# Second batch of an attention and gate kernel: its value projections one group later, its normalisation spread over the first group

## The diff under test

The second batch's four chunks start in the last step ahead of the first group and are spread over its eight units. None of its values are projected in the first group; the second and third group have six half tiles each, the fourth four. Its queries are projected at the end of the second group instead of the first, and stacked in the third. The first two chunks of the third batch are loaded at units 8 and 10 and not 2 and 4. In the steps before the first group, the turn of the output weight's maximum goes from step 3 to 4, and in the last one the row maxima's copy goes ahead of the second batch's chunks.

```diff
@@ -87,10 +87,17 @@
 
 THIRD_STATS_AT, THIRD_LATER, THIRD_CHUNKS_AT = (6, 7, 11, 12), 10, (19, 21, 27, 29)
 
-SECOND_AT = {-2: (("center", 0), ("scale", 0), ("center", 1), ("center", 3)),
-             -1: (("chunk_high", 0), ("scale", 1), ("remainder", 0), ("center", 2)),
-             0: (("chunk_high", 1), ("scale", 2), ("remainder", 1), ("scale", 3)), 1: (("chunk_high", 2), ("remainder", 2)),
-             2: (("chunk_high", 3),), 3: (("remainder", 3), ("fill_ones", None))}
+SECOND_AT = {-1: (("center", 0), ("center", 1)), 0: (("scale", 0),), 1: (("chunk_high", 0), ("scale", 1)),
+             2: (("remainder", 0), ("chunk_high", 1)), 3: (("center", 2), ("center", 3)),
+             4: (("remainder", 1), ("scale", 2)), 5: (("chunk_high", 2), ("scale", 3)),
+             6: (("remainder", 2), ("chunk_high", 3)), 7: (("remainder", 3), ("fill_ones", None))}
+SECOND_LOADS_AT = (8, 10)
+SECOND_VALUES_AT = {}
+for _g, _first, _parts in ((1, 0, (3, 4, 4, 5, 6, 7)), (2, 3, (3, 4, 4, 5, 6, 7)), (3, 6, (3, 4, 5, 6))):
+    for _k, _u in enumerate(_parts):
+        SECOND_VALUES_AT.setdefault((_g, _u), []).append((_first + _k // 2, _k % 2))
+SECOND_VALUES_LOW_AT = {(1, 5): 0, (1, 6): 1, (2, 0): 2, (2, 5): 3, (2, 6): 4, (3, 0): 5, (3, 5): 6, (3, 7): 7}
+SECOND_STACK_QUERIES_AT = ((2, 0), (2, 4))
 
 ENDING = {(7, 0): (("load_ff", 0),), (6, 0): (("load_ff", 1),), (6, 5): (("load_ff", 2),), (5, 2): (("load_ff", 3),),
           (4, 0): (("load_ff", 4),), (4, 2): tuple(("load_x2", b) for b in range(B - 2)),
@@ -125,7 +132,8 @@
         put(later + MOMENTS_IN_AT, "moments_in", b)
         for e, first in enumerate(chunks):
 
-            put(start + (LOAD_FIRST_AT[e] if e < 2 else chunks[e - 2] + LOAD_AFTER), "load_chunk", b, e)
+            first_loads = SECOND_LOADS_AT if b == 2 else LOAD_FIRST_AT
+            put(start + (first_loads[e] if e < 2 else chunks[e - 2] + LOAD_AFTER), "load_chunk", b, e)
             for after, stage in CHUNK_STAGES:
                 put(start + first + after, stage, b, e)
     return at
@@ -236,9 +244,8 @@
             add("first_pieces")
         if t == 2:
             add("weight_tops", 3)
-        if t == 3:
+        if t == 4:
             add("weight_turn", 3)
-        if t == 4:
             add("weight_scale", 3)
             add("weight_high", 3)
             add("weight_low", 3)
@@ -246,9 +253,9 @@
             add("max_chunk", 0, k)
         if t == 6:
             add("max_parts", 0)
-        second_batch(t - TT)
         if t == TT - 1:
             add("max_rows", 0)
+        second_batch(t - TT)
     add("values_low", 0, TT - 1)
 
     later = normalisation()
@@ -283,11 +290,14 @@
             if n + 2 < GROUPS:
                 for half, part in KEYS_AT.get(u, ())[0 if u else 1:]:
                     add("keys", n + 2, half, part)
-            if b + 1 < B:
+            if b == 0:
+                for t, part in SECOND_VALUES_AT.get((g, u), ()):
+                    add("values_in", 1, t, part)
+            elif b + 1 < B:
                 for k, part in VALUES_AT.get(u, ()):
                     add("values_in", b + 1, 2 * g + k, part)
-                if (g, u) == (0, 7):
-                    add("queries", b + 1)
+            if (g, u) == (0 if b else 1, 7) and b + 1 < B:
+                add("queries", b + 1)
             for step in maxima[1:]:
                 add(*step)
 
@@ -295,12 +305,15 @@
                 add("keys_low", n + 2, u // 2)
                 if u == 3:
                     a_unit_later(n, u, "keys_low_stack", n + 2)
-            if u in (5, 7) and b + 1 < B:
+            if b == 0 and (g, u) in SECOND_VALUES_LOW_AT:
+                add("values_low", 1, SECOND_VALUES_LOW_AT[g, u])
+            if b and u in (5, 7) and b + 1 < B:
                 add("values_low", b + 1, 2 * g + u // 6)
-            if (g, u) == (1, 0) and b + 1 < B:
+            if (g, u) == (1 if b else 2, 0) and b + 1 < B:
                 add("queries_low", b + 1)
-            if (g, u) in STACK_QUERIES_AT and b + 1 < B:
-                add("queries_stack", b + 1, STACK_QUERIES_AT.index((g, u)))
+            stack_at = STACK_QUERIES_AT if b else SECOND_STACK_QUERIES_AT
+            if (g, u) in stack_at and b + 1 < B:
+                add("queries_stack", b + 1, stack_at.index((g, u)))
             for stage, at in TAIL.items():
                 if b and (g, u) == at:
                     add(stage, b - 1)
```

## The computation

```python
# query (8, 1024, 512); H = 16 heads of D = 32
def attn(query, key, value, in_proj_weight, out_proj_weight):
    qkv = einsum('bte,fe->btf', query, in_proj_weight).reshape(b, t, 3, H, D)
    q, k, v = ...                      # q / sqrt(D)
    scores = where(causal, einsum('bhqd,bhkd->bhqk', q, k), -inf)
    out = einsum('bhqk,bhkd->bhqd', softmax(scores), v)
    return einsum('bte,fe->btf', out.reshape(b, t, e), out_proj_weight)

x = L0_attn_query
x = x + attn(layernorm(x), key, value, in_proj_weight, out_proj_weight)
# ffn: a scan of a gated state over the first axis (8 steps), then
#      tanh(x @ wo.T + c_final @ uo.T + bo)
x = x + ffn(layernorm(x), wf, uf, bf, wi, ui, bi, wc, uc, bc, wo, uo, bo, in_c)
```

## Baseline

| what | value |
|---|---|
| time, median of 3 (range) | 815.76 us (815.32 to 817.58) |
| the profiled execution: time, span of the slowest core | 817.16 us, 815.2 us |
| spans of the 8 cores | 804.8 to 815.2 us |
| TensorE (PE) busy | 750.7 us, 92% of the span |
| VectorE (DVE) busy | 533.9 us, 65% |
| ScalarE (ACT) busy | 465.5 us, 57% |
| GpSimd (POOL) busy | 380.0 us, 47% |
| share of the chain that ended last | PE 62%, DVE 14%, issue 6%, POOL 4%, ACT 4%, DMA 4% |

### Its profile

The page is one execution under the profiler, slowest core; times in us unless marked ns, Lnnn a source line. Parts: engine busy times, 40 slices in busy tenths (PEclk is TensorE's granted clock), DMA queues, the critical chain, the costliest instruction groups (busy, mean ns, idle before and its releaser), DMA issues.

```text
span 815.2 us, 21274 instructions; the slowest of 8 cores (804.8 to 815.2 us)
## 1 busy us (share of the span) xinstructions
PE 750.7 (92%) x8327; PEld 474.6 (58%) x8327; DVE 533.9 (65%) x1249; ACT 465.5 (57%) x947; POOL 380.0 (47%) x371
## 2 busy tenths in 40 slices
PE   8998898889999999989989998999999889999991
PEld 3443554454555556545545554565555589999990
DVE  6889767767785877678677858765564534443447
ACT  3725566556665767567667756776755752322223
POOL 5148346756773855567476737743433320000002
PEclk9998999999999999989999999999999999999997
DMA  8754556663666457566747574545864320300002
GB/s 260 238 136 138 167 129 188 181 202 103 219 179 190 139 155 216 166 180 186 227 115 210 136 210 121 150 130 155 256 196 109 115 113 15 131 2 3 3 2 103
DMA packets 74658, 119.71 MB, mean 147 GB/s; under 512 B 26176, under 2 KB 37440, under 8 KB 72512
## 3 DMA queue, kind: packets, MB, share of 16 engines
q1 hardware_dynamic: 67072, 110.10, 44.7%
q10 hardware_dynamic: 7488, 8.27, 4.0%
HBM read 75.28 MB, written 14.74 MB: 110 GB/s over the span
## 4 chain that ended last, share of the span: by engine, by line
PE 62%; DVE 14%; issue 6%; POOL 4%; ACT 4%; DMA 4%; SPq 2%; ACTq 2%; DVEq 0%; POOLq 0%
PE ps L854 48%; PE ps L1020 5%; PE ps L1000 3%; PE ps L971 2%; DVE xt L1538 2%; SPq L719 2%; PE ps L965 2%; POOL pt L1404 2%; DVE normed L1641 2%; DVE kstage L1557 1%; ACTq L1223 1%; PE ps L865 1%; POOL xt L1387 1%; DVE unmaxed L1584 1%; DMA v<-in_w_att 1%
## 5 line engine op out<-in xcount | busy, mean ns | idle before, releaser
L1404 POOL TENSOR_TENSOR pt<-p,pt 128x512 f16<-128x512 f32 (+7 forms) x256 | 209.1, 823 | 229.3 <-ACT p L1205 228.4
L854 PE MATMUL ps<-xn,w_in 128*128 128x512 f16 (+1 forms) x1152 | 211.4, 329 | 0.5 <-DVE xn L1478 0.5
L854 PE MATMUL ps<-w_in,xn 128*128 128x512 f16 x768 | 189.0, 385 | 2.3 <-POOL xn L1397 2.0
L1202 ACT ACTIVATE pt<-ps,exp_scale 128x512 f16<-128x512 f32 (+7 forms) x256 | 128.0, 500 | 65.6 <-PE ps L1002 59.0
L1205 ACT ACTIVATE p<-ps,exp_scale 128x512 f32<-128x512 f32 (+7 forms) x256 | 129.0, 504 | 10.3 <-POOL pt L1404 10.1
L1588 DVE CUSTOM_DVE_ANT_0 unmaxed<-ps,mask_q,mx_from 128x512 bf16<-128x512 f32 x128 | 93.9, 749 | 58.7 <-PE ps L971 56.8
L854 PEld LDWEIGHTS ps<-xn,w_in 128*128 128x128 f16 x1152 | 88.1, 98 | 73.7 <-issue 9.0
L1020 PEld LDWEIGHTS ps<-v,pt 128*128 128x128 f16 x2048 | 93.3, 98 | 51.0 <-issue 7.6
L854 PEld LDWEIGHTS ps<-w_in,xn 128*128 128x128 f16 x768 | 73.3, 98 | 79.6 <-issue 4.9
L1020 PE MATMUL ps<-v,pt 128*128 128x65 f16 x2048 | 105.7, 194 | 4.4 <-POOL pt L1404 3.1
L1000 PE MATMUL ps<-qs,ks 128*128 128x128 f16 (+7 forms) x1024 | 78.8, 197 | 9.4 <-ACT qs L1188 8.1
(11 more groups left out here) (141 smaller groups left out, 998.6 us busy)
## 6 DMA issues: line engine op xcount, KB each, us to landing
ks<-kstage SPq DMA_DIRECT2D x264, 64.0 KB, 2.1
piece<-in_w_ff SPq DMA_DIRECT2D x64, 256.0 KB, 4.4
xt<-in_x_t SPq DMA_DIRECT2D x26, 512.0 KB, 4.9
xs<-in_x_nat SPq DMA_DIRECT2D x24, 512.0 KB, 5.7
ff_dram<-piece_parts SPq DMA_DIRECT2D x32, 256.0 KB, 4.3
ks<-kstage ACTq DMA_DIRECT2D x120, 64.0 KB, 2.2
moments<-moments_dram SPq DMA_DIRECT2D x7, 1024.0 KB, 7.8
pt<-in_x_nat SPq DMA_DIRECT2D x8, 512.0 KB, 10.3
```

The lines of the kernel that those rows point to most:

```text
L854: last = nc.tensor.matmul(out, lhs(x, e), rhs(y, e), start=start and e == 0 and k == 0, stop=stop and e == EC - 1 and k == len(PASSES) - 1 ...
L1202: nc.scalar.activation(pt_v[:, u, 0, :, u * OWN:NQ], bank, ACT.Exp, scale=exp_scale[:, 0:1])
L1404: nc.gpsimd.tensor_tensor(pt_v[:, u, 1, :, u * OWN:NQ], p32[:, count % 2, :, 0:NQ - u * OWN], pt_v[:, u, 0, :, u * OWN:NQ], ALU.subtract). ...
```

## Timing with the edit

The edit hardly moved the run time (-0.33%).

The kernel after takes 813.93 us (median of 20 runs), against 816.22 us of the kernel before in the same comparison. The ratio is 0.9967, with a 95% interval of 0.9957 to 0.9977: 0.33% faster, about 2.3 to 2.7 us. The ratio leaves out executions in which half of the cores showed a lower granted clock and a longer span; the medians are of all 20.

What follows compares the result with a forecast made beforehand. The limit moves between engines, VectorE pacing the first group and TensorE busy later; 5.5 - 5.4 in the second group, 3.4 - 2.6 in the third and about 1 us of small gaps gain 2 us: 813.8 us, range 809.5 to 817.5.

Steps and rivals of the forecast that it cites:

- Lead at the second group: First group: TensorE work leaves and VectorE is spared two values remainders, so the second group starts 5 to 6 us earlier.
- VectorE as the pace: From the centring at 67.71 us to the next group's row maxima at 94.27 us, VectorE hardly rests and sets the pace.
- 8 us of TensorE work leaving: First group: four half tiles of values at about 1.3 us each and the queries, 2.84 us, leave TensorE.
- only spread, not removed: First group: VectorE's work on the second batch's chunks is spread over later steps and not removed.
- Cost in the second group: Two half tiles (2.6 us) and the queries (2.8 us) come back; with little idle time, 5.4 us eat the lead.
- The third group was forecast to start about when it did: Start of the third group: the second group's 5.4 us eat the lead, so it starts about when it did.
- Third group: TensorE is idle 3.4 us from 130 us, at GpSimd's moments wait; two added half tiles fill 2.6 us of it.
- The hole ahead of the last chunk of the third batch: The later TensorE hole, 2.6 us from 150 to 160 us, stays.
- The way to the other side: Strongest slower case: first group's 0.66 clock runs into the second, queries' stacking delays moments' load; 818 us; slower overall 0.22.
- The stacking of the queries: In the slower case, the queries' stacking, now just ahead of the load of the moments, delays that load.
- the forecast 2 us: The third batch's moments' load, now behind the queries' stacking and not the store, leaves about 2 us earlier.
- small gaps: A term of the sum: about 1 us of small gaps is filled.

## Looking back

### Why the prediction was right, and which of its steps were wrong

**The measured cause.** The kernel is faster because the normalisation of the second batch is spread over the first group, while the TensorE work that needs it has left that group. Before, two bounds stood one behind the other in the first group: VectorE's work with the second batch's chunks among the row maxima, 26.64 us from one group's maxima to the next on core 0, and TensorE work that needs the chunks, 8 us in all (four half tiles of values, six matmuls of 128x512 each, at 1.3 us, and the queries, 2.84 us), of which three half tiles and the queries stood behind the last chunk and ahead of the next group's start. Moving the values and queries to groups in which TensorE is busy nearly all the time uncovers VectorE's stretch but is repaid: with this move alone core 0 reached the second group 6.3 us earlier, its second group was 6.0 us longer, and the kernel took 830.71 us against 831.53, no difference within that chip's spread. What pays is the spreading of the chunks on top of it. With the chunks back in their old places and all else changed, VectorE's stretch was 25.50 to 25.53 us on the eight cores; with them spread it is 20.91 to 20.93. The whole kernel shows it too: on the chip of these runs the mean span of cores 0 to 3, whose clock stayed high, was 812.5 us before, 813.2 with the values' move alone, 812.5 with the copy and the turn moved alone, 813.9 with all but the spreading, and 808.6 with the whole change and 20 matmuls added that nobody reads. 10.09 us of lead less 5.85 in the second group and 1.87 in the third leave 2.37 us, and the kernel is 2.3 us faster in the medians (ratio 0.9967).

**Why spreading shortens VectorE's work** that it doesn't remove: bunched, the chunks' operations met those of GpSimd. On core 0 of the kernel before, the multiplication of a chunk that takes 1.21 us unhindered took 3.25 us at 69.10 us. GpSimd's subtraction, 2.35 us unhindered, ran from 67.95 to 71.28 us; it stretched to 3.33 us behind VectorE's own subtraction, which ended at 69.07, and VectorE's multiplication ended at 72.35, 1.1 us behind GpSimd's end. The Trainium skill, page "SBUF — State Buffer", section "Who interferes with whom", says that a VectorE instruction with two inputs in SBUF and a GpSimd instruction that reads SBUF exclude each other, and that the later one is blocked for the whole of the earlier. By that rule each starts its own duration about where the other ends, and the trace agrees: 69.07 + 2.35 and 71.28 + 1.21 are within 0.2 us of the ends. With the chunks put back they took VectorE 17.4 us ahead of the maxima, and spread they take 12.8 on seven cores (12.4 on core 0). Of the 4.5 us between, 1.2 are one remainder that now lies behind the maxima; the other 3.3 are waits that are gone.

**Lead at the second group, forecast 5 to 6 us: 10.1.** The direction and both ingredients were right, VectorE as the pace and 8 us of TensorE work leaving. The term was mis-sized. It took VectorE's durations as fixed ("only spread, not removed"), and the spreading cut 4.6 us of VectorE's stretch. And it did not count that the turn of the maxima, the matmul that transposes them for the next group, stood in TensorE's queue 3.8 us behind the maxima themselves, nor that VectorE's stretch began 1.1 us earlier.

**Cost in the second group, forecast 5.4 us: 5.85.** Right in size: two half tiles and the queries, and a few tenths for the clock.

**The third group was forecast to start about when it did: it started 4.2 us earlier**, as the lead was larger than the second group's cost.

**Third group, forecast 3.4 us idle, 2.6 filled, 0.8 gained: 1.9 lost.** This step was wrong. The idle time was read from the profiled core, where GpSimd waited 4.67 us for the moments (the factors of the third batch's normalisation) and the third group was 19.8 us long. On the seven others that wait was 1.31 to 2.93 us and the group 17.0 to 18.1 us, and with only the copy and the turn moved core 0 itself waited 1.68 us and its third group took 16.9. The second group of the kernel before, 16.85 us on all eight cores, shows a group with hardly a wait; by that the third, 17.8 us in the mean, had about 0.9 us to fill and not 3.4 (an estimate). After, it is 19.3 to 20.1 on all, and 2.6 us of added work cost 1.9 in the mean.

**The hole ahead of the last chunk of the third batch, forecast to stay: it stayed** (on core 0 TensorE was busy for 7.37 of 10 us before, 7.61 after, and GpSimd waited for the load 4.62 us before, 4.39 after). It may be the better place for the work: with one tile moved from the second to the fourth group the sixth group began 2.5 us earlier than with the whole change, and the kernel took 812.8 us against 818.1 of the kernel before, a ratio of 0.9942 (0.9916 to 0.9968); that interval overlaps the whole change's.

**The way to the other side, a low clock into the second group: half of it happened.** The granted clock was 0.50 from 80 to 90 us, the lower of its two levels, and the second group's first projection took 2.72 us on every core instead of 1.46, the next one 1.46 to 2.45. The first one's 1.3 us hardly reached the group's length: with the 20 added matmuls it was 21.83 us on a core with 1.46 us and 21.98 on one with 2.72. The second one's did: the group took 22.12 us on the core with 1.46 and 22.99 on the one with 2.45. The stacking of the queries did not delay the moments: they left at 116.74 us and not 122.75 on core 0, which is 5.3 us behind the third group's start and not 7.2, near the forecast 2 us.

The sum, 2 us gained, was near the measured 2.3 by luck, since its errors cancelled: 4.6 us too little lead, against 0.5 us too little cost in the second group, 2.7 us misjudged in the third, and about 1 us of small gaps that no run shows. The forecast of the time says less for the reasoning behind it than it seems.

The start of the first group came 5.5 us earlier, which the forecast left out, and it is worth next to nothing by itself: with the copy and the turn moved alone, the first group began at 67.91 us and not 73.47 on core 0, and the second at 98.38 and not 98.72, because TensorE then waited 7.59 us for VectorE.

### What to carry to other kernels

Moving work off a stage where one engine waits to a stage where that engine is busy gives the time back; look for the holes in all cores and in more than one execution, not in the profiled core alone, and put the work there. When VectorE and GpSimd both work on SBUF in one stretch, try to place their operations so that they alternate with other work: bunched, they lengthened each other here, and a move that changed no work shortened the chain by 4.6 us, 3.3 of it in waits and 1.2 in one operation that left the chain. A start that comes earlier counts only if the engine that ends the stage starts earlier too.

### What the runs showed of the hardware

- The same VectorE multiplication, 128x1024 in float32, took 1.21 to 3.25 us depending on what GpSimd did at the time; GpSimd's subtraction took 2.34 to 3.34.
- Twenty added matmuls, the last twelve in a row, lifted the granted clock over 78 to 90 us from 0.50 to 0.56 up to 0.80 to 0.96, and didn't save the clock of the work behind the pause that followed: behind pauses of 2.30 to 3.00 us the first projection took 2.72 us on five cores. On core 7, behind 2.14 us, the clock stayed up (1.46 us); on core 4, behind 2.10 us, it did not (1.95 us, then 2.44).
- A low clock at a group's start was paid by only a part: the second projection's time (1.46 to 2.45 us) shows in the second group's length (22.12 to 22.99), the first's (1.46 or 2.72) hardly (21.83 or 21.98).
- In one profiled execution of the kernel before, the wait for the same load of 1 MB was 4.67 us on one core and 1.31 us on another.
- The same kernel took 816.2, 818.1 and 831.5 us on three occasions, and three kernels with the same steps up to the first group began it at 67.3, 67.6 and 69.6 us in the mean of their cores.
